# Attention on four-head score blocks and matmuls of partial column width, with its work spread anew over VectorE, ScalarE and GpSimd

**Profile.** How to read it: one execution, slowest core, us unless ns; L and a number is a source line. 1 busy time by engine, 2 the same in 40 slices (tenths; PEclk the granted TensorE clock), 3 DMA queues, 4 the chain that set the end, 5 groups by cost and what they waited for, 6 DMA issues and landing times.

```text
span 1054.1 us, 21314 instructions
## 1 busy us (share of the span) xinstructions
PE 853.6 (81%) x6600; PEld 707.0 (67%) x6601; DVE 695.0 (66%) x1307; ACT 396.1 (38%) x910; POOL 506.2 (48%) x468
## 2 busy tenths in 40 slices
PE   2788899899999888616889888898898888797992
PEld 1455555555555555305889888788888878797982
DVE  4688899999999998495546446347447436463451
ACT  1244444444444444212334334334344334343431
POOL 1365566555655566132344445345445434544453
PEclk9999999999999999657998899999999989988997
DMA  7011111111111111231422432432423423223232
GB/s 228 10 21 31 31 30 30 32 33 40 30 30 30 30 30 37 67 108 32 101 48 45 105 45 52 101 50 51 105 45 52 104 45 100 51 41 50 42 55 36
DMA packets 74583, 58.10 MB, mean 55 GB/s; under 512 B 44200, under 2 KB 69816, under 8 KB 73528
## 3 DMA queue, kind: packets, MB, share of 16 engines
q0 software_dynamic: 18624, 26.11, 15.1%
q1 hardware_dynamic: 51064, 26.85, 8.8%
q10 hardware_dynamic: 4864, 4.75, 1.4%
HBM read 36.05 MB, written 21.64 MB: 55 GB/s over the span
## 4 chain that ended last, share of the span: by engine, by line
DMA 18%; issue 12%; PE 10%; POOL 3%; DVE 3%; ACT 3%; POOLq 1%; ACTq 1%; DVEq 0%
DMA out<-y,idx_s 14%; DMA gat<-rows,idx_g 4%; PE b_down L1187 2%; POOL gat L444 2%; PE b_gate L1175 2%; POOL out L455 1%; PE b_up L1175 1%; PE b_up L1170 1%; PE b_up L1169 1%; PE b_gate L1169 1%; DVE hf L953 1%; DVE sg L947 1%; PE b_gate L1170 1%; ACT wcol L594 1%; ACT y L620 1%
## 5 line engine op out<-in xcount | busy, mean ns | idle before, releaser
L444 POOL DMA_INDIRECT gat<-rows,idx_g x100 | 103.8, 1038 | 289.4 <-ACT wcol L594 243.8
L455 POOL DMA_INDIRECT out<-y,idx_s x96 | 159.4, 1660 | 33.2 <-issue 21.6
L415 POOL TENSOR_TENSOR kbd<-kt,hmask 128x1024 f32<-128x1024 f32 x64 | 122.1, 1929 | 71.9 <-ACT kt L519 71.9
L947 DVE SCALAR_TENSOR_TENSOR sg<-th,b_gate 128x512 f32<-128x512 f32 x96 | 66.0, 687 | 126.7 <-ACT th L601 126.4
L1187 PE MATMUL b_down<-w_hi,h_hi 128*128 128x256 f32 x384 | 113.2, 295 | 34.9 <-ACT y L620 32.0
L1169 PE MATMUL b_gate<-xh,w_hi 128*128 128x256 f32 x384 | 110.9, 309 | 30.6 <-issue 24.3
L609 ACT CAST h_hi<-hf 128x512 fp32r<-128x512 f32 x96 | 59.5, 620 | 161.4 <-DVE hf L953 161.3
L1187 PE MATMUL b_down<-w_hi,h_lo 128*128 128x256 f32 x384 | 110.6, 288 | 0.0
L1187 PE MATMUL b_down<-w_lo,h_hi 128*128 128x256 f32 x384 | 110.5, 288 | 0.0
L1170 PE MATMUL b_gate<-xh,w_lo 128*128 128x256 f32 x384 | 104.4, 291 | 0.0
L1187 PEld LDWEIGHTS b_down<-w_hi,h_hi 128*128 128x128 f32 x384 | 75.3, 196 | 40.6 <-issue 40.5
(11 more groups left out here) (163 smaller groups left out, 2086.7 us busy)
## 6 DMA issues: line engine op xcount, KB each, us to landing
w_raw<-w_ffn SPq DMA_DIRECT2D x8, 1536.0 KB, 7.5
rows<-x1n SPq DMA_DIRECT2D x32, 128.0 KB, 1.8
out<-acc SPq DMA_DIRECT2D x32, 128.0 KB, 1.8
cm<-ctx_t SPq DMA_DIRECT2D x64, 48.0 KB, 1.9
acc<-x ACTq DMA_DIRECT2D x1, 2048.0 KB, 12.4
gat<-rows,idx_g POOLq DMA_INDIRECT x100
acc<-x ACTq DMA_DIRECT2D x1, 1536.0 KB, 6.9
out<-y,idx_s POOLq DMA_INDIRECT x96, 3.8
```

The lines of the kernel that those rows point to most:

```text
L415: l = nc.gpsimd.tensor_tensor(kbd[p][:, b], kt[p][:, :, b, :].unsqueeze(2).broadcast_to([P, KD, HG, KEYS]), hmask[:].unsqueeze(1).unsqueez ...
L444: nc.gpsimd.indirect_dma_start(gat[:, s, :], None, rows, bass.IndirectOffsetOnAxis(idx_g[:, s:s + 1], 0)).then_inc(gathered, 16)
L455: nc.gpsimd.indirect_dma_start(out, bass.IndirectOffsetOnAxis(idx_s[:, s:s + 1], 0), y[:, s, :], None, compute_op=ALU.add).then_inc(added, 16)
L947: dve.scalar_tensor_tensor(sg[half][:], th[half][:], 1.0, gate, ALU.add, ALU.mult).then_inc(sg_done, 1)
```

**Starting point.**

- median of 3 executions: 1056.19 us (1053.71 to 1056.70)
- the profiled execution, its span: 1055.9 us, 1054.1 us
- busy over the whole span: PE 81%, DVE 66%, POOL 48%, ACT 38%
- stretch 0 to 60 us, busy: PE 31.39 us, DVE 34.93 us
- stretch 360 to 420 us, busy: PE 52.98 us, DVE 55.02 us
- stretch 540 to 1054 us (experts), busy, clock: PE 428.50 us of 514 us, 0.94
- ACT squares of `b_qk` L504, logarithm L533, exponential L535: 597, 331, 230 ns
- ACT `qt<-b_qkt` 128x256 L515: 565 ns
- DVE sum of squares L740, `qkn<-b_qk` L783: 677, 692 ns
- DVE `xn` L747; `rsq` L776, L778, L780: 404; 179, 192, 192 ns
- POOL additions L396, powers L398: 189, 548 ns
- PE transposes `b_qkt` L1059, 4 records a tile: 287 ns each

**Computes.**

```python
x = x + xattn(layernorm(x), ctx)            # x (64, 64, 256), ctx (64, 64, 128)
x = x + ffn(layernorm(x))                   # top-p mixture of 8 experts
# xattn, 16 heads of 16 channels
y_main, y_dca = y[:, :-16], y[:, -16:]      # 48 + 16 keys of each sequence
q = _ln((x @ Wq + bq).reshape(b, s1, H, HD), qn_w, qn_b)   # normalised per head
k, v = split(y_main @ Wk + bk, y_main @ Wv + bv); k = _ln(k, kn_w, kn_b)
k_dca, v_dca = split(y_dca @ Wkv_dca + bkv_dca);  k_dca = _ln(k_dca, ...)
ctx = softmax(q @ k.T * SCALE) @ v + softmax(q @ k_dca.T * SCALE) @ v_dca
return ctx @ Wo + bo
```

**Change tried.** A tile's context comes in an order that puts the 96 main keys of its two sequences ahead of the 32 others, once for the keys (`ck`) and once for the values. Key projections are four matmuls of 32 output partitions each, value projections eight of 64 by 128; the two biases of keys and queries are added by one 512-column matmul whose operands now have 128 rows, 124 of them zero. Scores are eight matmuls of 64 rows, 64 output partitions and 256 columns in place of four of 128 rows and 512 columns; the spread keys are half as large. VectorE spreads the values by a masked product. Both layer normalisations of rows go to ScalarE as `x * rstd - mean * rstd`, the refinement of the heads' reciprocal roots goes to GpSimd. Steps are distributed anew: seven in place of six, with new lists for each engine.

```diff
-        hmask = sb("hmask", [P, HG])
-        pmask = sb("pmask", [P, D])
+        hmask = sb("hmask", [P, QUAD])
+        pmask = sb("pmask", [P, 2])
...
+        rmask = sb("rmask", [P, P], f32r)
...
+        bias_r = sb("bias_r", [P, 3, D], f32r)
...
-        STAGES = 6
+        STAGES = 7
...
+            def load_keys(tile):
+
+                before_tile(sp, qk_ps, tile.t)
+                sp.dma_start(ck[tile.par][:], ctx_t[:, bass.ds(tile.t * P, P)]).then_inc(key_in[tile.par], 16)
+
+            def load_values(tile):
 
                 before_tile(sp, v_ps, tile.t)
-                b0 = tile.t * (BPT * KEYS)
-                src = ctx_t[:, bass.ds(b0, BPT * KEYS)].rearrange("p (b k) -> p b k", k=KEYS)
                 for buf, lo, hi in ((cm[tile.par], 0, KEYS_MAIN), (cd[tile.par], KEYS_MAIN, KEYS)):
-                    for copy in range(2):
-                        sp.dma_start(buf[:].rearrange("p (b c) k -> p b c k", c=2)[:, :, copy, lo:hi],
-                                     src[:, :, lo:hi]).then_inc(ctx_in[tile.par], 16)
+                    src = ctx_t[:, bass.ds(tile.t * P + lo * BPT, (hi - lo) * BPT)]
+                    sp.dma_start(buf[:, :, lo:hi], src.rearrange("p (b k) -> p b k", b=BPT)).then_inc(value_in[tile.par], 16)
...
-                pool.wait_ge(rs2a_done, t + 1)
-                nc.gpsimd.tensor_tensor(rs2[p][:, 1:2], rs2[p][:, 0:1], minus_half[:, 0:1], ALU.pow).then_inc(rs2_done, 1)
+                pool.wait_ge(rs2a_done, 2 * t + 1)
+                nc.gpsimd.tensor_tensor(rs2[p][:, 1:2], rs2[p][:, 0:1], minus_half[:, 0:1], ALU.pow).then_inc(rs2a_done, 1)
+                pool.wait_ge(rs2a_done, 2 * t + 2)
+                goes_on()
+                nc.gpsimd.tensor_scalar(rs2[p][:, 0:1], mv2[p][:, 0:1], rs2[p][:, 1:2], -1.0,
+                                        ALU.mult, ALU.mult).then_inc(rs2_done, 1)
...
+            def rstd_heads(tile):
+
+                t, p = tile.t, tile.par
+                y, v, w = rsq[p][:, 1, :], rsq[p][:, 2, :], rsq[p][:, 0, :]
+                pool.wait_ge(rsqa_done, t + 1)
+                nc.gpsimd.tensor_tensor(v, y, y, ALU.mult).then_inc(nr_done, 1)
+                pool.wait_ge(nr_done, 3 * t + 1)
+                nc.gpsimd.tensor_tensor(v, v, ss[p][:], ALU.mult).then_inc(nr_done, 1)
+                pool.wait_ge(nr_done, 3 * t + 2)
+                goes_on()
+                nc.gpsimd.tensor_scalar(v, v, -0.5, 1.5, ALU.mult, ALU.add).then_inc(nr_done, 1)
+                pool.wait_ge(nr_done, 3 * t + 3)
+                nc.gpsimd.tensor_tensor(w, v, y, ALU.mult).then_inc(rsq_done, 1)
 
             def spread_keys(tile):
 
                 t, p = tile.t, tile.par
                 pool.wait_ge(qkt_done, t + 1)
                 before_tile(pool, s_ps, t)
-                for b in range(BPT):
-                    l = nc.gpsimd.tensor_tensor(
-                        kbd[p][:, b], kt[p][:, :, b, :].unsqueeze(2).broadcast_to([P, KD, HG, KEYS]),
-                        hmask[:].unsqueeze(1).unsqueeze(3).broadcast_to([P, KD, HG, KEYS]), ALU.mult)
-                l.then_inc(kbd_done, 1)
-
-            run_tiles(pool, [(4, normalise), (5, rstd2), (0, rstd1), (2, spread_keys)])
+                full = [P, KD * BPT, QUAD, KEYS]
+                nc.gpsimd.tensor_tensor(
+                    kbd[p][:].rearrange("p g b h k -> p (g b) h k"),
+                    kt[p][:].rearrange("p g b k -> p (g b) k").unsqueeze(2).broadcast_to(full),
+                    hmask[:].unsqueeze(1).unsqueeze(3).broadcast_to(full), ALU.mult).then_inc(kbd_done, 1)
+
+            run_tiles(pool, [(2, spread_keys), (5, rstd2), (1, rstd_heads), (0, rstd1), (3, normalise)])
...
-                nc.scalar.activation(sq[p][:], b_qk[:, 0, :], ACT.Square).then_inc(sq_done, 1)
+                nc.scalar.activation(sq[p][:, :, 0:HD], b_qk[:, 0, :].rearrange("p (h d) -> p h d", d=HD), ACT.Square).then_inc(sq_done, 1)
...
+            def normalise_x(tile):
+                t, p = tile.t, tile.par
+                act.wait_ge(rs1_done, t + 1)
+                before_tile(act, xnt_ps, t)
+                goes_on()
+                nc.scalar.activation(xn[p][:], acc[:, bass.ds(t, 1), :].rearrange("p o d -> p (o d)"), ACT.Identity,
+                                     bias=rs1[p][:, 0:1], scale=rs1[p][:, 1:2]).then_inc(xn_done, 1)
...
+            run_tiles(act, [(2, scale_shift), (1, evacuate_xnt), (4, probs_t_first), (3, exponentials),
+                            (6, evacuate_x1nt), (1, squares), (4, probs_t_second), (6, evacuate_logits),
+                            (5, normalise_x1), (1, first_rstd), (4, evacuate_context), (0, normalise_x)])
...
-            def normalise_x(tile):
-                t, p = tile.t, tile.par
-                ve.wait_ge(mv1_done, t + 1)
-                ve.wait_ge(rs1_done, t + 1)
-                before_tile(ve, xnt_ps, t)
-                dve.tensor_scalar(xn[p][:], acc[:, bass.ds(t, 1), :].rearrange("p o d -> p (o d)"),
-                                  mv1[p][:, 0:1], rs1[p][:, 1:2], ALU.subtract, ALU.mult).then_inc(xn_done, 1)
...
-                dve.tensor_tensor(vbd[p][:], b_v[:, 0, :].rearrange("p (b d) -> p b d", b=BPT),
-                                  pmask[:].unsqueeze(1).broadcast_to([P, BPT, D]), ALU.mult).then_inc(vbd_done, 1)
+                full = [P, BPT * PAIRS, 2, HD]
+                dve.tensor_tensor(vbd[p][:].rearrange("p b a s d -> p (b a) s d"),
+                                  b_v[:, 0, 0:D].rearrange("p (n d) -> p n d", d=HD).unsqueeze(2).broadcast_to(full),
+                                  pmask[:].unsqueeze(1).unsqueeze(3).broadcast_to(full), ALU.mult).then_inc(vbd_done, 1)
...
-                ve.wait_ge(rsqa_done, t + 1)
-                v, y, w = rsq[p][:, 2, :], rsq[p][:, 1, :], rsq[p][:, 0, :]
-                dve.tensor_tensor(v, ss[p][:], eps_heads[:], ALU.add)
-                dve.scalar_tensor_tensor(w, y, -0.5, y, ALU.mult, ALU.mult).then_inc(nr_done, 1)
-                ve.wait_ge(nr_done, 3 * t + 1)
-                dve.tensor_tensor(v, v, w, ALU.mult).then_inc(nr_done, 1)
-                ve.wait_ge(nr_done, 3 * t + 2)
-                dve.scalar_tensor_tensor(w, v, 1.5, y, ALU.add, ALU.mult).then_inc(nr_done, 1)
-                ve.wait_ge(nr_done, 3 * t + 3)
+                ve.wait_ge(rsq_done, t + 1)
                 before_tile(ve, qkt_ps, t)
                 dve.tensor_tensor(qkn[p][:].rearrange("p (h d) -> p h d", d=HD),
                                   b_qk[:, 0, :].rearrange("p (h d) -> p h d", d=HD),
-                                  w.unsqueeze(2).broadcast_to([P, 2 * HEADS, HD]), ALU.mult).then_inc(qkn_done, 1)
+                                  rsq[p][:, 0, :].unsqueeze(2).broadcast_to([P, 2 * HEADS, HD]), ALU.mult).then_inc(qkn_done, 1)
...
-            run_tiles(ve, [(5, residual_stats), (0, stats), (3, subtract_max), (0, normalise_x), (3,
-                      values_diagonal), (1, sum_squares), (5, normalise_x1), (1, normalise_heads), (3, sums)], biases)
+            run_tiles(ve, [(3, values_diagonal), (3, subtract_max), (5, residual_stats), (3, sums), (1, sum_squares), (0, stats),
+                           (1, normalise_heads)], biases)
...
                 for g in range(KD):
                     for b in range(BPT):
                         rows = slice(b * SEQ, (b + 1) * SEQ)
-                        l = te.matmul(b_s[rows, g, :], qt[p][:, g, rows],
-                                      kbd[p][:, b, g].rearrange("p h k -> p (h k)"), start=True, stop=True)
+                        for r in range(P // (QUAD * HD)):
+                            quad = slice(r * QUAD * HD, (r + 1) * QUAD * HD)
+                            l = te.matmul(b_s[rows, r, g * QUAD * KEYS:(g + 1) * QUAD * KEYS], qt[p][quad, g, rows],
+                                          kbd[p][quad, g, b].rearrange("p h k -> p (h k)"), start=True, stop=True)
...
-            def keys_queries(tile):
+            def project_keys(tile):
 
                 t, p = tile.t, tile.par
                 if isinstance(t, int) and t == 0:
                     pe.wait_ge(prep, PREP_ALL)
-                pe.wait_ge(ctx_in[p], (tile.i + 1) * 64)
+                pe.wait_ge(key_in[p], (tile.i + 1) * 16)
                 before_tile(pe, qkn_done, t, ago=1)
-                keys = b_qk[:, 0, D:2 * D]
-                te.matmul(keys, cm[p][:, 1:1 + BPT, :].rearrange("p b k -> p (b k)"), wkm_s[:, 0:D], start=True, stop=False)
-                te.matmul(keys, cd[p][:, 1:1 + BPT, :].rearrange("p b k -> p (b k)"), wkd_s[:, 0:D], start=False, stop=False)
-                te.matmul(keys, rmask[:], bias_r[:, 1, :], start=False, stop=True)
+                group = P // QUAD
+                for n in range(QUAD):
+                    w = wkm_s if n * group < BPT * KEYS_MAIN else wkd_s
+                    te.matmul(b_qk[n * group:(n + 1) * group, 0, D:2 * D], ck[p][:, n * group:(n + 1) * group], w[:, 0:D],
```

(127 more changed lines are left out.)

30 lines of the change are left out of this document (14 added, 16 removed).

**Effect.** Change in run time: -7.7%.

The kernel after takes 974.13 us at the median of 4 runs (969.63 to 978.15), the kernel before 1056.22 us beside it: ratio 0.9226, 95% interval 0.9181 to 0.9271. The profiled execution has a span of 976.4 us, against 1054.1 us.

A forecast was written before the change was run, and what follows sets the result against it. VectorE was taken to bound the attention stage before, and a 9.4 us loop after, 9.8 us a tile with collisions. Saving 3.0 us on 32 tiles (96 us), with about 9 returned, gave 1056 less 87, 969 us, range 940 to 1005.

The forecast's parts named there:

- VectorE sets the pace: Attention stage before: VectorE repeats every 12.83 us and is busy 57.77 of 60 us, TensorE close behind at 53.68.
- GpSimd holds VectorE: Attention stage: x1's normalisation (2.08 us) and a 32-column addition (1.89) last only as long as a GpSimd product.
- the 4.9 us that the forecast took off VectorE: Attention tile: two held operations, the other normalisation (0.40) and three refinements (0.56) leave VectorE, 4.93 us in all.
- TensorE's term: Attention tile: scores and values about halve, keys shrink by about 0.9, so 11.5 us becomes about 8.4.
- The feared stops at each switch of block size: Attention stage: every switch between block sizes stops TensorE, part of the way to slower.
- ring: Attention tile: loop from keys' matmul through queries, squares, sum, roots and product, 9.4 us; with collisions 9.8 a tile.
- 9 us for a longer preparation and a seventh step: Whole attention stage: these return about 9 us of the 96 us saved over 32 tiles.
- The way to slower: Attention stage: partial-width blocks don't run together, scores and values double, 14 us or more a tile, about 1105 us; slower 0.03.

**Why the number was right and its main reason was not.**

The forecast was 969 us with a range of 940 to 1005; measured were 974.13 us. The number came out by luck in good part: its main reason was wrong, and two errors in its sum cancelled. A tile is the 128 tokens that the attention stage handles in one pass of its loop, 32 in all. The main cause of the outcome is that TensorE's busy time in a tile of the attention stage fell from 11.24 to 8.19 us, by matmul blocks of partial height and width that run side by side. With these blocks alone in the kernel before, and nothing but what belongs to them (the half-size key spread, the value spread, the context layout), it took 982.9 us (ratio 0.930). With everything else of the change but the blocks, the keys given buffers of their own, it took 1040.6 us (0.985). Without such buffers the same kernel took 1090.7 us (1.0314), as each load of context came 1.9 us too late for the keys.

- **"VectorE sets the pace" was wrong.** This is the step that failed. VectorE was busy 94.8% of the stage and TensorE 89.8%, and the forecast took the higher share for the limit. Part of VectorE's share was no work: the normalisation of x1 took 2.08 us where the same form takes 0.40, because it was held until a GpSimd product ended. With VectorE's list merely reordered in the kernel before, its busy share fell to 89.1%, it waited nearly 1 us a tile for ScalarE, and the tile stayed at 12.5 us (kernel ratio 1.0044). The Trainium skill, *Perfetto Trace Analysis*, Identifying the Most-Contended Engine, says that the engine with the highest occupancy is the most contended and is to be optimised first, with TensorE's headroom judged by its weight loads' share (58% of this stage) and not by its matmuls'. By either share that points at VectorE; the runs disagree, and they decide.
- **That GpSimd holds VectorE was read rightly.** In the reordered kernel x1n took 0.41 us ahead of the key spread. But the time so freed was slack. So was nearly all of the 4.9 us that the forecast took off VectorE (it left 7.9 us of work, measured were 7.5): without the blocks, the relief and the new order took only 0.56 us off the tile, 12.52 to 11.96. With VectorE's work put back into the kernel after, where it came to 1.9 us a tile, as the smaller key spread holds VectorE less, it took 975.9 us (ratio 0.9217, against 0.9226 without).
- **TensorE's term was right in its sum, not in its parts.** Forecast was a fall from 11.5 to about 8.4 us a tile; measured by busy share were 11.24 and 8.19. Scores were to halve and went from 1.93 to 1.09 us. The values were forecast to fall from 2.4 to 1.2 us, but the 2.4 added two groups of records that overlap; together they occupied 1.89 us, and then 1.09. Keys and queries fell by 0.91, as forecast. Those three make 2.55 us, close to the 2.63 that the blocks alone gave; the last 0.4 us came with the rest of the change. The feared stops at each switch of block size did not eat it: in 240 to 300 us the busy time fell although the records rose from 407 to 633.
- **The tile was 9.90 us, forecast 9.8, by another ring.** A ring is a loop of waits from engine to engine that closes with the next tile. The forecast led it through the queries' matmuls and the squares. The squares were done 0.86 us before their sum began. The path that bound ran through the softmax: the product that normalises keys and queries per head, TensorE up to the first probability transposes, a copy, the exponentials, the sums, and only then the sum of squares, as VectorE's list puts it behind them. With the exponentials moved ahead of that copy, one swap in ScalarE's list, the tile fell to 9.36 us and the kernel to 962.2 us.
- **The sum held by luck, by two errors that cancel.** The tile before was taken as 12.83 us from one pair of operations; the mean is 12.52, so the saving was 2.62 us a tile and not 3.0. In return nothing was given back: the forecast set 9 us for a longer preparation and a seventh step, but the first key spread came 5.3 us earlier and the drain was no longer. The way to slower, blocks that do not run together, did not occur; its price was summed too low, as 4.3 us more on 11.5 a tile would have been 15.8 us a tile and far above the 1105 us given.

So the new order and the relief of VectorE brought little by themselves, 16 us without the blocks and about 9 us beside them (982.9 less 974.1; routing began 7.1 us earlier, and the intervals of the two ratios just overlap). Which of the two brings that is open: VectorE's part was only undone within the new order, where it made no difference, and never done by itself. Open is also what the half-size key spread does alone. With the blocks alone VectorE's busy time fell too, from 11.87 to 9.23 us a tile, because it was held for less time; that this made the gain is argued against by the runs above, but the spread was not halved by itself. The first key spread came 3.7 us earlier with the blocks alone already; why was not tried.

**What to carry to other kernels.**

Before an engine's busy share is taken for the limit, look whether any of its operations lasts longer than the same form elsewhere and ends with another engine's: such time is waiting under the name of work. Then count each engine's real work and its waits in one step; the pacemaker is the engine whose work and unavoidable waits fill the step, even if another shows a higher share, and reordering the suspect's list is a cheap way to find out. In a loop of engines with fixed lists, the ring that binds can run through an operation only because it stands ahead of another in a list, so follow which wait ends last and try one swap.

**What was not expected of the hardware.**

- A VectorE operation held through a GpSimd product counts as busy in the trace: 0.19 us of work on 32 columns shows as 1.89 us. Held were a tensor-scalar operation from SBUF, the on-chip memory, to SBUF (0.40 us, up to 2.08) and operations with two SBUF inputs (0.18, up to 1.90). The softmax reductions, 1.28 us for the two, kept their time under the same spread. The Trainium skill, *SBUF — State Buffer*, Who interferes with whom, gives the rule for it: VectorE and GpSimd share one pair of ports as an exclusive lock that those two kinds take and reductions do not. The trace agrees in all three.
- Eight matmuls of 64 rows, 64 output partitions and 256 columns took 1.09 us where four of 128 rows and 512 columns took 1.93, at the same granted clock of 1.00: 0.56 and not 0.5. The Trainium skill, *TensorEngine Tiling (Array Packing)*, Tiling Modes, says that four 64 by 64 tiles run independently and that a change of mode drains the engine; by the busy time the first is seen here. Weight loads behind a change of size stood idle for 0.17 us (scores) to 0.41 us (head transposes) a tile; the trace does not name what for, and ahead of the scores it was 0.5 us in the kernel before, so the drain is not shown.
